# Cross-attention and low-rank FFN on 8 cores: second k and v weights moved behind the first units of o and q

**Profiler page.** One profiled execution on the slowest core, in us unless ns is written; L12 is line 12 of the kernel. 1 busy time (PEld: TensorE's weight loads), 2 busy tenths in 40 slices (PEclk: granted clock), 3 DMA queues, 4 the chain that ended last, 5 costly groups with the idle time before them and its releaser, 6 DMA issues.

```text
span 116.9 us, 2060 instructions; the slowest of 8 cores (114.4 to 116.9 us)
## 1 busy us (share of the span) xinstructions
PE 103.9 (89%) x793; PEld 91.6 (78%) x793; DVE 67.9 (58%) x118; ACT 53.5 (46%) x134; POOL 23.5 (20%) x23
## 2 busy tenths in 40 slices
PE   6979199999960799999999999999999997899980
PEld 6979198999960599789799799799777776789970
DVE  0271067351005995984974984984989787545422
ACT  5232263200009186288068068077087995177520
POOL 3040007703000470400400400400920007040000
PEclk9999999999997559999999999999999999999999
DMA  2999999999999999999998699997100000000002
GB/s 34 259 239 322 287 317 357 357 325 317 325 339 364 319 331 345 319 303 345 277 350 297 202 336 290 317 300 259 40 0 0 0 0 0 0 6 0 0 0 90
DMA packets 6632, 25.05 MB, mean 214 GB/s; under 512 B 1104, under 2 KB 1584, under 8 KB 4448
## 3 DMA queue, kind: packets, MB, share of 16 engines
q1 hardware_dynamic: 6416, 24.74, 66.2%
q0 software_dynamic: 64, 0.20, 0.9%
q10 hardware_dynamic: 144, 0.00, 0.1%
HBM read 24.67 MB, written 0.26 MB: 213 GB/s over the span
## 4 chain that ended last, share of the span: by engine, by line
PE 62%; DMA 18%; SPq 11%; ACT 2%; DVE 2%; issue 2%; DVEq 0%
DMA raw<-wv_d 18%; PE QB L535 18%; SPq L199 8%; PE YB L558 7%; PE YB L562 6%; PE YB L559 6%; PE SB L583 5%; PE OB L610 5%; PE OB L701 2%; PE TP L593 2%; SPq L205 2%; PE QB L708 2%; PE SB L712 1%; PE OB L625 1%; ACT probs L318 1%
## 5 line engine op out<-in xcount | busy, mean ns | idle before, releaser
L383 DVE TENSOR_TENSOR wl<-raw,wh 128x1024 fp32r<-128x1024 f32 x20 | 28.3, 1418 | 11.2 <-ACT wh L268 11.1
L535 PE MATMUL QB<-xT,raw 128*128 128x128 f32 x256 | 33.1, 287 | 0.5 <-DVE t L383 0.5
L535 PEld LDWEIGHTS QB<-xT,raw 128*128 128x128 f32 x256 | 31.3, 200 | 1.7 <-DVE t L383 0.9
L268 ACT ACTIVATE wh<-raw 128x1024 fp32r<-128x1024 f32 x20 | 20.5, 1051 | 16.8 <-DMA raw<-wv_d 13.4
L246 POOL TENSOR_TENSOR qT<-t 128x512 f32<-128x512 f32 x8 | 10.3, 1282 | 49.5 <-DVE t L383 49.4
L383 DVE TENSOR_TENSOR t<-QB,cos 128x512 f32<-128x512 f32 x10 | 6.9, 688 | 17.6 <-PE QB L535 11.4
L558 PE MATMUL YB<-wh,oh 128*128 128x512 f32 x28 | 12.0, 429 | 0.0
L318 ACT ACTIVATE probs<-sm,rmax 128x64 f32<-128x64 f32 x32 | 10.7, 336 | 2.0 <-DVE rmax L448 2.0
L559 PE MATMUL YB<-wh,ol 128*128 128x512 f32 x28 | 11.1, 395 | 0.0
L268 ACT ACTIVATE pT<-TP 128x256 f32<-128x256 f32 x8 | 3.0, 380 | 15.4 <-PE TP L593 15.4
L583 PEld LDWEIGHTS SB<-kT,qT 64*128 64x128 f32 x128 | 7.8, 187 | 2.4 <-POOL qT L246 1.8
(11 more groups left out here) (108 smaller groups left out, 134.9 us busy)
## 6 DMA issues: line engine op xcount, KB each, us to landing
raw<-wo_d SPq DMA_DIRECT2D x8, 1024.0 KB, 13.1
raw<-wq_d SPq DMA_DIRECT2D x6, 1024.0 KB, 19.7
raw<-wq_chunks_d SPq DMA_DIRECT2D x8, 256.0 KB, 9.3
v<-v_d SPq DMA_DIRECT2D x1, 1376.0 KB, 14.4
raw<-wk_chunks_d SPq DMA_DIRECT2D x4, 256.0 KB, 6.2
raw<-wv_chunks_d SPq DMA_DIRECT2D x4, 256.0 KB, 9.1
raw<-wk_d SPq DMA_DIRECT2D x1, 1024.0 KB, 15.3
raw<-wv_d SPq DMA_DIRECT2D x1, 1024.0 KB, 21.0
```

The source lines that it names most:

```text
L268: return nc.scalar.activation(dst, src, ACT.Copy)
L383: return nc.vector.tensor_tensor(o, a, b, op)
L535: return nc.tensor.matmul(dst[:, n // 2, n % 2], raw[:, slot(u), c, n * P:(n + 1) * P], src[:, c, :], start=start, stop=c == CHUNKS - 1, s ...
```

**Starting point.**

| what | value |
|---|---|
| time, median of 3 runs | 118.72 us (118.08 to 129.13) |
| the profiled execution's own time | 118.72 us |
| its span on the slowest core (core 5) | 116.9 us; the other cores 114.4 to 116.8 |
| granted TensorE clock, mean, by core | 0.954 to 0.985; core 5 0.971 |
| busy, core 5 | PE 103.9 us (89%), DVE 67.9 (58%), ACT 53.5 (46%), POOL 23.5 (20%) |
| DMA | 25.05 MB, nearly full from 5 us to 72 us |
| one high copy of a piece (ACT, L268, 128x1024) | 1.05 us mean, x20 |
| one low subtraction of a piece (DVE, L383, 128x1024) | 1.42 us mean, x20 |
| rope multiplication of a bank (DVE, L383, 128x512) | 0.69 and 0.68 us |
| longest wait of ScalarE by section 5 | 16.8 us before L268, of it 13.4 for raw<-wv_d |
| chain that ended last | PE 62%, DMA 18% (raw<-wv_d), SyncE's queue 11% |

**Task.**

```python
# x, ctx: (16, 64, 512) fp32; H = 32 query heads, KVH = 8 key heads, D = 128
def xattn(x, ctx, pos, mask, Wq, Wk, Wv, Wo):       # called with layernorm(x), ctx
    q = heads(x @ Wq, 32); k = heads(ctx @ Wk, 8); v = heads(ctx @ Wv, 8)
    q = q * cos[pos] + rotate_half(q) * sin[pos]
    k = k * cos[pos] + rotate_half(k) * sin[pos]
    scores = where(mask == 0, -1e9, q @ repeat(k, 4).T / sqrt(128))
    return merge(softmax(scores) @ repeat(v, 4)) @ Wo     # Wo: (4096, 512)

def ffn(x, U1, V1, U2, V2, b1, b2):                 # rank 128, 2 x 1376 inner features
    gate, up = split((x @ U1) @ V1 + b1)
    return ((silu(gate) * up) @ U2) @ V2 + b2

x = x + xattn(layernorm(x), ctx, ...)
return x + ffn(layernorm(x), ...)
```

**Patch.** The list UNITS gets another order: q2, q3 and o0 come ahead of the second k, and the second v comes behind q4 (before, k1 was sixth and v1 eighth; now k1 is eighth and v1 tenth). TensorE's program follows it: o0 is multiplied behind q3, k1 behind the transposition of probs(1), and v1 behind that of probs(2). The rope table is transposed behind the projection q0 instead of ahead of it. The second v is projected into a QB bank in turn with the ropes (`turn`, `vacated`) instead of YB. The stage loops of ScalarE and VectorE are written out call by call; in ScalarE `exp(0)` now stands ahead of every split of a unit behind v0, and the split of v0 stands ahead of the rope tables in ScalarE and ahead of the rope products in VectorE.

```diff
--- before.py
+++ after.py
@@ -35,10 +35,8 @@
 
 
 
-UNITS = [("k", 0), ("q", 0), ("v", 0), ("q", 1), ("q", 2), ("k", 1), ("q", 3), ("v", 1)]
-for _g in range(4, NG):
-    UNITS += [("q", _g), ("o", _g - 4)]
-UNITS += [("o", _g) for _g in range(NG - 4, NG)]
+UNITS = [("k", 0), ("q", 0), ("v", 0), ("q", 1), ("q", 2), ("q", 3), ("o", 0), ("k", 1), ("q", 4), ("v", 1), ("q", 5),
+         ("o", 1), ("q", 6), ("o", 2), ("q", 7), *(("o", _g) for _g in range(3, NG))]
 HALVES = [slice(0, E // 2), slice(E // 2, E)]
 AT = {u: n for n, u in enumerate(UNITS)}
 PROJECTIONS = [u for u in UNITS if u[0] != "o"]
@@ -53,9 +51,6 @@
 PIECES = [(u, a) for u in SPLIT_UNITS for a in (0, 2)]
 NTH_PIECE = {piece: n for n, piece in enumerate(PIECES)}
 
-
-START = 2
-EARLY, LATE, DRAIN = [1] * NG, [1] * NG, 2
 WARM_START, WARM_RANK, WARM_DEV = 14, 4, 2
 
 RAW, PARTS, OUTS = 8, 3, 3
@@ -64,6 +59,8 @@
 
 ROPES = [u for u in UNITS if u[0] in "qk"]
 NTH_ROPE = {u: n for n, u in enumerate(ROPES)}
+
+TURNS = [u for u in UNITS if u in ROPES or u == ("v", 1)]
 
 
 def xattn_ffn(nc, t):
@@ -130,7 +127,6 @@
         OB = es.enter_context(nc.psum_tensor("OB", [P, B, 512], F32))
         all_scores = SB[:, :, 0:B * S]
         heads_out = OB[:, :, 0:GH * S].rearrange("p b (h q) -> p h b q", h=GH)
-        VB = [OB[:, 0], YB]
         TQ, UB, RB, DB = SB[:, 0], SB[:, 1], SB[:, 1], SB[:, 0]
         GATE, UPB, ZB, FB = [*QB, YB], [SB[:, 0], OB[:, 0], SB[:, 1]], OB[:, 1], [TP, YB]
 
@@ -181,6 +177,15 @@
 
             return (lo_ok, NTH_PIECE[u, 2] + 1) if u in SPLIT_UNITS else multiplied(u)
 
+        def turn(u):
+
+            return OB[:, 0] if u == ("v", 0) else QB[TURNS.index(u) % 2][:]
+
+        def vacated(u):
+
+            before = TURNS[TURNS.index(u) - 2]
+            return (v_ok, 2) if before == ("v", 1) else (rope_mul, NTH_ROPE[before] + 1)
+
         def rows(c):
             return P if c < CH - 1 else CL
 
@@ -307,7 +312,7 @@
 
             def values(i):
                 act.wait_ge(*multiplied(("v", i)))
-                copy(v[:, i * E:(i + 1) * E], VB[i][:]).then_inc(v_ok, 1)
+                copy(v[:, i * E:(i + 1) * E], turn(("v", i))).then_inc(v_ok, 1)
 
             def exp(g):
                 act.wait_ge(sm_max, g + 1)
@@ -338,21 +343,43 @@
             deviation(0)
             table(ACT.Exp)
             rows_by_features()
+            high(2)
             tables_by_place()
-            high(START)
             values(0)
-            for s in range(NG):
-                high(EARLY[s])
-                if s >= 1:
-                    probs_by_keys(s - 1)
-                exp(s)
-                if s >= 1:
-                    heads_high(s - 1)
-                high(LATE[s])
-                if s == 1:
-                    values(1)
-            probs_by_keys(NG - 1)
-            high(DRAIN)
+            exp(0)
+            high(1)
+            probs_by_keys(0)
+            high(1)
+            exp(1)
+            heads_high(0)
+            probs_by_keys(1)
+            exp(2)
+            high(2)
+            heads_high(1)
+            high(2)
+            probs_by_keys(2)
+            exp(3)
+            values(1)
+            heads_high(2)
+            high(2)
+            probs_by_keys(3)
+            exp(4)
+            heads_high(3)
+            high(3)
+            probs_by_keys(4)
+            exp(5)
+            high(1)
+            heads_high(4)
+            high(1)
+            probs_by_keys(5)
+            exp(6)
+            heads_high(5)
+            high(4)
+            probs_by_keys(6)
+            exp(7)
+            heads_high(6)
+            high(1)
+            probs_by_keys(7)
             act.wait_ge(ucol_full, 1)
             nc.scalar.activation(ucol[:], UB[:, 0:RANK], ACT.Copy, scale=1.0 / E).then_inc(ucol_ok, 1)
             heads_high(NG - 1)
@@ -429,7 +456,7 @@
                     dve.wait_ge(table_ok, n + 1)
                 if r >= 2:
                     dve.wait_ge(rot_ok, r - 1)
-                q = QB[r % 2][:]
+                q = turn(u)
                 tt(t1[:, r % 2].rearrange("p b i h q -> p b (i h) q"), q.rearrange("p (b i q) -> p b i q", b=B, q=S),
                    cos[:, n].unsqueeze(2).to_broadcast([P, B, 2 * 2, S]), ALU.mult)
                 tt(t2[:, r % 2].rearrange("p b i h q -> p (b i) h q"), q.rearrange("p (i h q) -> p i h q", h=2, q=S),
@@ -468,23 +495,55 @@
             inverse_deviation(0)
             dve.wait_ge(scale_ok, 1)
             nc.vector.tensor_scalar(xn[:], x[:], mv[:, 0:1], scale[:], ALU.subtract, ALU.mult).then_inc(xn_ok, 1)
+            low(2)
             rope_products(("k", 0))
-            low(START)
             rope_products(("q", 0))
             rope_products(("q", 1))
-            for s in range(NG):
-                masked(s)
-                low(EARLY[s])
-                normalise(s)
-                if s + 2 < NG:
-                    rope_products(("q", s + 2))
-                if s == 0:
-                    rope_products(("k", 1))
-                if s >= 1:
-                    heads_low(s - 1)
-                low(LATE[s])
-            low(DRAIN)
-            heads_low(NG - 1)
+            masked(0)
+            normalise(0)
+            rope_products(("q", 2))
+            masked(1)
+            low(2)
+            heads_low(0)
+            normalise(1)
+            rope_products(("q", 3))
+            masked(2)
+            normalise(2)
+            low(2)
+            heads_low(1)
+            rope_products(("k", 1))
+            rope_products(("q", 4))
+            masked(3)
+            low(1)
+            normalise(3)
+            low(1)
+            heads_low(2)
+            low(1)
+            rope_products(("q", 5))
+            masked(4)
+            low(1)
+            normalise(4)
+            heads_low(3)
+            rope_products(("q", 6))
+            low(1)
+            masked(5)
+            low(1)
+            normalise(5)
+            low(1)
+            heads_low(4)
+            rope_products(("q", 7))
+            low(1)
+            masked(6)
+            low(1)
+            normalise(6)
+            heads_low(5)
+            low(3)
+            masked(7)
+            low(1)
+            normalise(7)
+            heads_low(6)
+            low(1)
+            heads_low(7)
 
 
             dve.wait_ge(*multiplied(("o", NG - 2)))
@@ -522,14 +581,14 @@
 
                 kind, r = u[0], NTH_ROPE[u]
                 src = xT if kind == "q" else cf
-                dst = QB[r % 2][:].rearrange("p (b i h q) -> p i h b q", b=B, i=2, h=2)
+                dst = turn(u).rearrange("p (b i h q) -> p i h b q", b=B, i=2, h=2)
                 if tiles[0] == 0:
                     if r == 0:
                         pe.wait_ge(c_in, 16)
                     if u == ("q", 0):
                         pe.wait_ge(xT_ok, 1)
                     if r >= 2:
-                        pe.wait_ge(rope_mul, r - 1)
+                        pe.wait_ge(*vacated(u))
 
                 def tile(c, n, start):
                     return nc.tensor.matmul(dst[:, n // 2, n % 2], raw[:, slot(u), c, n * P:(n + 1) * P], src[:, c, :],
@@ -567,8 +626,10 @@
             def values(i):
                 if i == 0:
                     pe.wait_ge(cl_ok, 1)
+                else:
+                    pe.wait_ge(*vacated(("v", 1)))
                 for a in (0, 2):
-                    product(VB[i], ("v", i), ch, cl, (a, a + 1))
+                    product(turn(("v", i)), ("v", i), ch, cl, (a, a + 1))
 
             def scores(g):
 
@@ -614,8 +675,6 @@
             def output(g, chunks, dst=YB, cols=slice(0, E)):
                 if chunks[0] == 0:
                     heads_read(g)
-                    if g == 0:
-                        pe.wait_ge(v_ok, 2)
                 product(dst, ("o", g), oh[:, g % OUTS], ol[:, g % OUTS], chunks, first=g in (0, NG - 1),
                         last=g >= NG - 2, cols=cols)
 
@@ -632,33 +691,59 @@
             for c in range(EC):
                 ins = nc.tensor.transpose(TQ[:, c * P:(c + 1) * P], xn[:, c * P:(c + 1) * P], ident[:])
             ins.then_inc(xT_full, 1)
+            project(("q", 0))
             pe.wait_ge(rope_in, 16)
             for i in range(3):
                 ins = nc.tensor.transpose(TP[:, i * P:(i + 1) * P], rope[:, i], ident[:])
             ins.then_inc(table_full, 1)
-            project(("q", 0))
             values(0)
             project(("q", 1))
-            for s in range(NG):
+            scores(0)
+            project(("q", 2))
+
+            scores(1)
+            transpose_probs(0)
+            project(("q", 3), (0, 1))
+            attend(0)
+            project(("q", 3), (2, 3))
+            output(0, (0, 1))
+            output(0, (2, 3))
+
+            scores(2)
+            transpose_probs(1)
+            project(("k", 1))
+            attend(1)
+            project(("q", 4))
+
+            scores(3)
+            transpose_probs(2)
+            values(1)
+            attend(2)
```

(42 more changed lines are left out.)

**After the run.** Faster: a run takes 5.6% less time than it did.

The changed kernel takes 112.47 us (median of 4 runs), the kernel before 118.72 us ahead of the change; side by side the ratio is 0.9442, 95% interval 0.9312 to 0.9571. In the profiled executions the slowest core's span goes from 116.9 to 110.3 us, the other cores' from 114.4 to 116.8 down to 108.7 to 110.1. The other runs are 111.5, 112.12 and 112.83 us after, 118.08 and 118.72 us before.

A forecast was written before the change was run, and what follows sets the result against it. TensorE was taken to set the end, waiting on a softmax held up by v1. About 6.6 us removed less 0.4, 0.6 and 1.1 gave 4.5, perhaps 5 us off 118.7: forecast 114.0 us, range 112.2 to 116.2.

The forecast's parts named there:

- main cause: Around probs(0) and q3: TensorE waits for a softmax held up by v1's copy ahead of exp(0); 4.17 and 0.51 us idle.
- k1 and v1 come later: Order of weight units: heads 0 to 15 don't need k1 and v1, so the change lets them land later; no separate size.
- The size of what is removed: Around probs(0) and q3: idle 4.17 and 0.51 us plus half of q3 at 3.78 instead of 1.9, about 6.6 us.
- The size of the new waits: Losses: 0.4 us at q1's start, 0.6 at the first product with v, about 1.1 at output(0) behind q3.
- the sum: Whole kernel: 6.6 - 0.4 - 0.6 - 1.1 = 4.5 us gained, perhaps 5 where later stages lose nothing.
- I expect nothing of the rope wait: Ahead of q0: the 2.61 us wait goes without gain, as v0's second half and k0's bank hold q1.
- The way to the other side: Short waits lower the clock twice more, VectorE's order adds 0.5 us in six stages: 121.2 us; slower by over 2%, 0.04.
- a clock that falls twice more: Around v0, q1 and output(0): short waits lower the clock twice more, some 4 us each time at half speed.
- short waits in six stages: In six stages VectorE's fixed order adds a wait of 0.5 us each, entered as 3 us.

**Why the prediction was right.**

The prediction said 114.0 us with a range of 112.2 to 116.2; the time is 112.47 us. Direction and main cause were right; one step missed, and the gain was underrated: the time lies near the lower end of the range.

- **The main cause, shown.** In the kernel before ScalarE's program had the copy of v1, a weight unit that lands at 35.2 us, ahead of exp(0), whose input was ready at 26.9 us, and the copy of o0 (landed at 41 us) ahead of pT(0), the copy of the transposed probabilities out of PSUM. ScalarE runs its calls in order, so TensorE stood 4.17 us ahead of the transposition and 0.51 ahead of q3, and then ran at half clock. Putting the softmax calls of stages 0 to 3 ahead of the copies, with weights still landing in the old order, gave 114.23 us beside 118.82, a ratio of 0.9677, and no wait of TensorE was left between the start of scores(1) and that of scores(2) (8.6 us on every core where the kernel before has 9.4 to 15.7). Putting one copy of o0 ahead of exp(0) again in the changed kernel lost 4.5 to 5.9 us in that stretch (cores 0 to 3), and their slowest span went from 109.3 to 110.1 us back to 116.2 to 117.5, that of the kernel before.
- **It takes more than one call.** With exp(0) alone moved ahead the kernel was not faster (123.99 beside 123.27 us): pT(0), behind the next copy, held TensorE for 6.27 us on core 3.
- **"k1 and v1 come later" as a reason.** The forecast named the calls and the later weights together. The order of the units was not what gained: from the start of scores(0) to the end the old order with new call places takes 85.0 to 85.2 us on every core, the changed kernel 84.3 to 85.8. The new order saves 0.6 to 0.8 us on four cores and brings a wait of its own, 0.8 plus 0.2 us on the slowest two, because o0 is now multiplied right behind q3. The difference between that kernel and the changed one (114.23 and 112.47 us, on different chips) arises before scores(0), which starts at 24.4 to 25.1 us instead of 23.7 to 27.3.
- **The size of what is removed.** Forecast were the two waits and the slow clock, 6.6 us. On core 5 the stretch from scores(1) to scores(2) had 15.7 us for 8.6 us of work, 7.1 us lost; the half clock also slowed the transposition (0.69 for 0.44 us) and the product with v (0.85 for 0.72).
- **The size of the new waits.** Forecast were 0.4 us for a later start of q1, 0.6 at pT(0) and 1.1 ahead of the product with o0, 2.1 in all. q1 starts at 20.7 us and not at 21.4, so 0.4 fell away; the wait at pT(0) is 0.25 for 0.6, since o0 landed at 31.45 and not at 32.1, and that ahead of o0 is 0.83 for 1.1. This term was the one sized wrong: 1.1 us, not 2.1 (cores 5 and 7; cores 0, 1, 2 and 6 have almost no wait there). On core 5 scores(7), with the same work ahead of it in both kernels, starts 6.05 us earlier (at 82.34 instead of 88.39), where 4.5 to 5 were forecast.
- **A term that was not in the sum.** Between scores(7) and the end core 5 gains another 0.7 us; the 0.60 us wait of TensorE ahead of the last unit of o is gone, because VectorE now does three subtractions ahead of the last masked maximum. When four subtractions were put behind it instead, the same wait grew to 2.18 us.
- **The step that missed: "I expect nothing of the rope wait".** The forecast was that the wait for the rope table ahead of q0 goes and gives nothing. For core 5 this was right, since its clock held behind 2.61 us and v0 bound q1; that it held was luck, as it fell behind 2.12 to 2.57 us on other cores in other runs. The forecast looked at one core. Where the clock fell the wait was dear: on core 2 before the change q0 took 6.10 us instead of 3.74 and scores(1) started at 37.2 us, now at 33.2 (k1's 3.67 us added). With the rope transposition alone put back ahead of q0 in the changed kernel, cores 0 to 3 took 109.2, 111.3, 112.3 and 113.8 us instead of 109.2 to 109.6; the core whose wait was 1.82 us lost nothing, the one with 3.10 us ran q0 in 5.37 us and lost 2.0. In the kernel before this loss was hidden, because a core that was late here waited less for v1 (core 2: 9.4 us in the stretch, core 5: 15.7). Once the wait for v1 is gone it sets the slowest core: with only the softmax calls of stages 0 to 3 moved, the slowest core took 112.2 to 112.6 us, in the changed kernel 109.7 to 111.0. Moving the rope transposition and v0's copies together secures these some 2 us; the transposition moved by itself, with v0's copies still behind the tables, only turned into a wait of 2.12 us ahead of v0.
- **The way to the other side.** This was a clock that falls twice more, and short waits in six stages. A clock that falls again at the new short waits did not occur: all eight cores of the profiled execution show 1.000 for the whole span. A wait of 0.5 us in each stage by VectorE's fixed order did not occur either: from scores(4) to scores(6) a stage takes 8.6 us, as before.

What stays open: a kernel with the old order of units and v0's copies also moved ahead was not run. The parts measured (24.4 to 25.1 us to scores(0), 85.0 to 85.2 from there) add up to about the changed kernel's spans, an estimate.

**What to carry to other kernels.**

When an engine that runs in order both prepares weights and serves the chain of the softmax, look for each preparing call that waits on a DMA and ask what stands behind it: it must be nothing that TensorE wants before that data lands. Moving one call is not enough if the next one is behind another such copy, and the order at the end of the program has to be kept apart from that at the start. Read the timelines of all cores before a wait is called free: a wait of 2 to 3 us that costs almost nothing by its length can cost 1 to 2.4 us by the clock behind it, and that loss may be hidden behind a later wait that the change removes.

**What the runs showed of the hardware.**

- The length of a wait alone didn't tell whether the granted clock falls behind it. Of the 56 waits of TensorE for the rope table in seven kernels on eight cores, the 9 below 2 us (1.26 to 1.99) left q0 at 3.74 us; of the 29 from 2.12 to 2.98 us 18 were followed by a q0 of 5.0 to 5.4 us; of the 18 from 3.04 to 3.90 us 16 by one of 4.8 to 6.2, while q0 stayed at 3.74 us behind 3.24 and 3.59 us. On core 1 of the kernel before the clock had fallen with a wait of 1.81 us ahead of the transposition followed by 0.76 ahead of q3, whose first half took 3.79 us.
- Under full load there is a clock of 0.81 as well, on some cores and not on others: with the rope table ahead of q0 in the changed kernel, cores 2 and 3 had it from 30 to 36 us, cores 0 and 1 had 1.00.
- One fp32 matmul call of 128x128 is two matmul instructions: 12 calls were 24 instructions and 2.94 us, 36 calls 72 and 8.30 us. So a unit of k or q, 16 calls, is 32 matmul instructions in the trace (16 for half of q3), and not the 64 of the description of the kernel.
